# A decoder block with ternary feed-forward weights: one load queue, 16-bit turns of rounded rows, products sized by halves, new orders

**Profiler page.** The page is one execution under the profiler, slowest core; times in us unless marked ns, Lnnn a source line. Parts: engine busy times, 40 slices in busy tenths (PEclk is TensorE's granted clock), DMA queues, the critical chain, the costliest instruction groups (busy, mean ns, idle before and its releaser), DMA issues.

```text
span 133.0 us, 3327 instructions; the slowest of 8 cores (130.6 to 133.0 us)
## 1 busy us (share of the span) xinstructions
PE 110.5 (83%) x1196; PEld 79.4 (60%) x1196; DVE 91.4 (69%) x240; ACT 90.2 (68%) x190; POOL 67.8 (51%) x89
## 2 busy tenths in 40 slices
PE   0039999998999999889989989999999649986292
PEld 0029688575676778666866856865757218643170
DVE  1324691554539688995998973789999996799721
ACT  2121836649977976896596969589889855979530
POOL 5401110006856969856978846588678530253001
PEclk9999999999999999999999999999999995999959
DMA  3689689992000049900000000000000000011002
GB/s 82 106 280 296 185 261 303 334 333 101 2 5 5 5 158 170 145 5 5 2 0 5 0 5 0 0 0 10 0 0 5 0 0 0 0 43 40 0 0 79
DMA packets 5135, 9.88 MB, mean 74 GB/s; under 512 B 1280, under 2 KB 2944, under 8 KB 4608
## 3 DMA queue, kind: packets, MB, share of 16 engines
q1 hardware_dynamic: 4544, 8.86, 24.5%
q10 hardware_dynamic: 576, 0.82, 2.3%
HBM read 8.63 MB, written 1.05 MB: 73 GB/s over the span
## 4 chain that ended last, share of the span: by engine, by line
PE 57%; DVE 22%; issue 7%; DMA 5%; POOL 5%; ACT 3%; SPq 0%; DVEq 0%; POOLq 0%
PE bank L437 9%; DMA bits<-in_bits 5%; PE pair L522 5%; PE pair L480 4%; PE bank L461 3%; PE pair L539 3%; PE bank L490 3%; PE pair L545 3%; DVE cmax L1350 3%; PE bank L502 3%; DVE gate L1334 2%; PE bank L632 2%; PE pair L584 2%; PE pair L575 2%; PE pair L588 2%
## 5 line engine op out<-in xcount | busy, mean ns | idle before, releaser
L1550 POOL TENSOR_TENSOR p_lo<-p_full 128x512 f16<-128x512 f32 x32 | 34.2, 1084 | 21.8 <-ACT p_full L907 21.8
L1240 DVE TENSOR_REDUCE neg_max<-pair 128x8 f32<-128x1024 f32 x16 | 19.6, 1223 | 10.9 <-PE pair L545 10.8
L907 ACT ACTIVATE p_full<-pair 128x512 f32<-128x512 f32 x32 | 18.1, 603 | 3.7 <-PE pair L588 3.6
L1560 POOL TENSOR_TENSOR row_rstd<-row_ve,minus_half 128x1 f32<-128x1 f32 x8 | 5.2, 652 | 13.4 <-DVE row_ve L1279 11.4
L437 PE MATMUL bank<-h_t,wq 128*128 128x128 f32 x64 | 9.8, 301 | 0.5 <-ACT h_t L869 0.5
L437 PEld LDWEIGHTS bank<-h_t,wq 128*128 128x128 f32 x64 | 8.6, 209 | 1.3 <-ACT h_t L869 0.9
L885 ACT CAST stack_self<-pair 128x512 f16<-128x512 f32 x14 | 7.6, 592 | 2.3 <-PE pair L480 2.3
L430 PE MATMUL bank<-ident,h 128*128 128x128 f32 x8 | 2.1, 357 | 8.3 <-ACT ident L861 8.3
L632 PE MATMUL bank<-wo,yt 128*128 128x256 f32 x32 | 8.8, 398 | 0.0
L1513 POOL TENSOR_TENSOR rstd<-ve,minus_half 128x1 f32<-128x1 f32 x4 | 2.2, 551 | 12.8 <-DVE ve L1185 12.8
L522 PE MATMUL pair<-bits 64*128 64x512 bf16 (+1 forms) x64 | 8.0, 325 | 0.7 <-ACT stack_self L885 0.5
(11 more groups left out here) (174 smaller groups left out, 326.8 us busy)
## 6 DMA issues: line engine op xcount, KB each, us to landing
raw_gate<-in_gate SPq DMA_DIRECT2D x1, 1024.0 KB, 15.2
raw_up<-in_up SPq DMA_DIRECT2D x1, 1024.0 KB, 17.0
raw_down<-in_down SPq DMA_DIRECT2D x1, 1024.0 KB, 18.8
stack_cross<-parts_k SPq DMA_DIRECT2D x8, 128.0 KB, 5.3
ctx_t<-in_ctx_t SPq DMA_DIRECT2D x1, 512.0 KB, 9.9
wo<-in_wo SPq DMA_DIRECT2D x2, 256.0 KB, 10.5
parts_k<-k_parts SPq DMA_DIRECT2D x2, 256.0 KB, 2.4
out_x<-x SPq DMA_DIRECT2D x4, 128.0 KB, 1.7
```

What stands on the lines that cost most here:

```text
L907: nc.scalar.activation(p_full[i % NBUF][:, half * H4:(half + 1) * H4, :], per_head(bank[2 + half]), ACT.Exp).then_inc(exp_done, 1)
L1240: nc.vector.tensor_reduce(nm, pair[first][:, :, :].rearrange("p n (h t) -> p n h t", t=T), AXX, ALU.max, negate=True).then_inc(max_done, 1)
L1550: nc.gpsimd.tensor_tensor(p_lo[i % NBUF][:, own, :], p_full[i % NBUF][:, own, :], leads_of(i)[:, own, :], ALU.subtract).then_inc(pl_done, 1)
```

**Starting point.**

- median of 3 runs: 137.17 us (135.83 to 137.33)
- the profiled execution, its own time: 134.8 us
- its span on the slowest core: 133.0 us (cores 130.6 to 133.0)
- TensorE busy, matmuls: 110.5 us, 83%
- VectorE busy: 91.4 us, 69%
- ScalarE busy: 90.2 us, 68%
- GpSimd busy: 67.8 us, 51%
- chain that ended last: PE 57%, DVE 22%, issue 7%, DMA 5%, POOL 5%, ACT 3%

**Reference program.**

```python
def act_quant(x):     # for each row
    scale = 127.0 / clip(max(abs(x), axis=-1), 1e-05)
    return clip(round(x * scale), -128.0, 127.0) / scale

def weight_quant(w):  # one scale for the whole weight
    scale = 1.0 / clip(mean(abs(w)), 1e-05)
    return clip(round(w * scale), -1.0, 1.0) / scale

def bitlinear(x, w):
    return einsum('bsi,oi->bso', act_quant(x), weight_quant(w))

x = x + self_attention(layernorm(x), Wq, Wk, Wv, Wo)     # softmax(q k^T / 4) v
x = x + cross_attention(layernorm(x), ctx, mask, side, Wq, bq, Wk, bk, Wv, bv, Wo, bo)
h = layernorm(x)
x = x + bitlinear(silu(bitlinear(h, w_gate)) * bitlinear(h, w_up), w_down)
```

**Modification.**

- The first two self-attention weights are asked for on SyncE's queue right behind the first rows, the value weight behind the second rows and the table; the slice of the table that holds the identity comes alone on ScalarE's queue.
- Feed-forward rows: ScalarE writes mean - row from PSUM; VectorE takes their largest magnitude before the factor of the variance is known and multiplies it in afterwards, with the sign.
- Products of gate and up: the largest magnitude is taken for each half of 512, then for both. The scale of the output is a step of its own.
- Rounded integers: 2^14 is added beside 1.5 * 2^23, so that the lower 16 bits of the fp32 number are a bf16 pattern; TensorE turns those halves as bf16 and the reader takes them as unsigned integers less 2^14.
- The sum of the exponentials is kept from zero in place, and in self-attention alone.
- The lists of steps of all engines and USES are written anew. SIZED_BY_POOL is all zeros, so GpSimd sizes nothing.

```diff
@@ loads
             sp.dma_start(x[:, 0, :], a["x"][:, 0, :]).then_inc(x_in[0], 16)
-            sp.dma_start(bits[:, :], a["bits"]).then_inc(bits_in, 16)
+            for n in ("wq1", "wk1"):
+                sp.dma_start(w[n][:, :, :], a[n]).then_inc(w_in[n], 16)
             sp.dma_start(x[:, 1, :], a["x"][:, 1, :]).then_inc(x_in[1], 16)
+            sp.dma_start(bits[:, P:], a["bits"][:, P:]).then_inc(bits_in, 16)
+            sp.dma_start(w["wv1"][:, :, :], a["wv1"]).then_inc(w_in["wv1"], 16)
             sp.dma_start(x[:, 2:B, :], a["x"][:, 2:B, :]).then_inc(x_in[2], 16)
...
+            act.dma_start(bits[:, 0:P], a["bits"][:, 0:P]).then_inc(ident_in, 16)
             act.dma_start(pick_cols[:, :, :, :], a["pick"]).then_inc(cols_in, 16)
-            for n in ("wq1", "wk1", "wv1"):
-                act.dma_start(w[n][:, :, :], a[n]).then_inc(w_in[n], 16)
@@ turns of rounded rows and products, TensorE
+        def lower(ap):
+            return ap.bitcast(BF16).rearrange("p (n s) -> p n s", s=2)[:, :, 0]
+        def turned_integers(ap, n):
+            return ap.bitcast(U16)[:, 0:n]
-                    last = nc.tensor.transpose(out[:, kk * T:(kk + 1) * T], f_round[:, b, kk * P:(kk + 1) * P], ident[:, :])
+                    last = nc.tensor.transpose(out[:, kk * T:(kk + 1) * T], lower(f_round[:, b, kk * P:(kk + 1) * P]), bf[:, IDENT:IDENT + P])
-                    last = nc.tensor.transpose(columns("cT", b, half)[:, j * T:(j + 1) * T], c[b % 2][:, col:col + P], ident[:, :])
+                    last = nc.tensor.transpose(columns("cT", b, half).bitcast(BF16)[:, j * T:(j + 1) * T], lower(c[b % 2][:, col:col + P]), bf[:, IDENT:IDENT + P])
@@ ScalarE
+            def ffn_centred(b):
+                act.wait_ge(mv_done, b + B + 1)
+                nc.scalar.activation(f_rows[:, b, :], columns("wo", b + B), ACT.Identity, bias=row_mv[:, b + B, 0:1], scale=-1.0).then_inc(fr_centred, 1)
-                nc.scalar.activation(f_round[:, b, :], f_rows[:, b, :], ACT.Copy, bias=MAGIC, scale=row_scale[:, b:b + 1]).then_inc(fr_round, 1)
+                nc.scalar.activation(f_round[:, b, :], f_rows[:, b, :], ACT.Copy, bias=MAGIC + TURNING, scale=row_scale[:, b:b + 1]).then_inc(fr_round, 1)
-                nc.scalar.activation(cc, cc, ACT.Copy, bias=MAGIC, scale=cmax[:, b, 3:4]).then_inc(c_round, 1)
+                nc.scalar.activation(cc, cc, ACT.Copy, bias=MAGIC + TURNING, scale=cmax[:, b, 3:4]).then_inc(c_round, 1)
@@ VectorE
-                link(dve, nc.vector.tensor_scalar(l_safe[n % 2][:, :], y_sum[n % 2][:, :, DH], 1e-9, None, ALU.max), y_step, n + 1)
-                nc.vector.reciprocal(l_inv[n % 2][:, :], l_safe[n % 2][:, :]).then_inc(l_ready, 1)
+                sums = y_sum[n % 2][:, :, DH]
+                if not is_cross(u):
+                    link(dve, nc.vector.tensor_scalar(sums, sums, 1e-9, None, ALU.max), y_step, n + 1)
+                nc.vector.reciprocal(l_inv[n % 2][:, :], sums).then_inc(l_ready, 1)
...
+            def ffn_size(b):
+                dve.wait_ge(fr_centred, b + 1)
+                nc.vector.tensor_reduce(act_inv[:, b:b + 1], f_rows[:, b, :], AXX, ALU.max, apply_absolute_value=True).then_inc(fr_size, 1)
             def ffn_rows(b):
                 n, one = FR * b, slice(b, b + 1)
+                dve.wait_ge(rs_ready, b + B + 1)
+                dve.wait_ge(fr_size, b + 1)
+                link(dve, nc.vector.tensor_scalar(amax[:, one], act_inv[:, one], row_rstd[:, b + B:b + B + 1], 1e-5, ALU.mult, ALU.max), fr_step, n + 1)
+                link(dve, nc.vector.reciprocal(act_inv[:, one], amax[:, one]), fr_step, n + 2)
+                nc.vector.tensor_scalar(row_scale[:, one], act_inv[:, one], row_rstd[:, b + B:b + B + 1], -QMAX, ALU.mult, ALU.mult).then_inc(fr_scaled, 1)
-                link(dve, normed(b + B, f_rows[:, b, :]), fr_step, n + 1)
-                link(dve, nc.vector.tensor_reduce(act_inv[:, one], f_rows[:, b, :], AXX, ALU.max, apply_absolute_value=True), fr_step, n + 2)
...
+            def product_size(b, j):
+                products_ready(dve, b, j)
+                nc.vector.tensor_reduce(csize[:, b, j:j + 1], c[b % 2][:, j * HALF:(j + 1) * HALF], AXX, ALU.max, apply_absolute_value=True).then_inc(c_sized, 1)
             def product_range(b):
...
+                link(dve, nc.vector.scalar_tensor_tensor(out=cmax[:, b, 0:1], in0=csize[:, b, 0:1], scalar=csize[:, b, 1:2], in1=prod_scale[:, one],
+                                                         op0=ALU.max, op1=ALU.mult), q_step, n + 1)
-                link(dve, nc.vector.tensor_reduce(cmax[:, b, 0:1], c[b % 2][:, :], AXX, ALU.max, apply_absolute_value=True), q_step, n + 1)
@@ the last steps of VectorE's list
             gated(3, 0)
             gated(3, 1)
+            output_scale(1)
             products(3, 1)
+            product_size(3, 0)
+            product_size(3, 1)
             product_range(3)
             round_products()
+            output_scale(2)
             turned_products()
+            output_scale(3)
             last_output()
```

The start of TensorE's list, as it was and as it is:

```diff
 turn_rows(0), queries(0), keys(0), turn_rows(1), picks("q1", 0),
-self_values(0), picks("k1", 0), queries(1), turn_rows(2), plain_scores(0, 0), keys(1), queries(2)
+picks("k1", 0), keys(1), queries(1), turn_rows(2), plain_scores(0, 0), plain_scores(0, 1), keys(2)
```

More of the change, by code:

```diff
@@ L91 @@
 USES = (
[L92 to L99, removed]
[4 rows of a table removed]
-    ("turned", 6, 0), ("pv", 5, 1), ("plain", 7, 0), ("turned", 6, 1), ("fT", 0), ("plain", 7, 1), ("gate", 0, 0), ("yT", 5),
[5 rows of a table removed]
-    ("down", 3),
[8 rows of a table added]
+    ("turned", 3, 1), ("q2", 1), ("nmT", 4), ("wo", 2), ("wsum", 1), ("pv", 3, 0), ("pick", "q2", 1), ("turned", 4, 0),
[10 rows of a table added]
 )
@@ L194, in build @@
         y_rest, y_sum = sb("y_rest", [P, H8, VW], F32), [sb(f"y_sum{j}", [P, H8, VW], F32) for j in range(2)]
-        l_safe, l_inv = [sb(f"l_safe{j}", [P, H8], F32) for j in range(2)], [sb(f"l_inv{j}", [P, H8], F32) for j in range(2)]
+        l_inv = [sb(f"l_inv{j}", [P, H8], F32) for j in range(2)]
         y, yt = [sb(f"y{j}", [P, D], F32) for j in range(2)], [sb(f"yt{j}", [P, KT, T], F32) for j in range(2)]
@@ L718, in _ @@
             plain_scores(0, 0)
-            keys(1)
+            plain_scores(0, 1)
+            keys(2)
+            picks("k1", 1)
+            turn_rows(3)
             queries(2)
[L721 to L729, removed]
+            self_values(0)
             turn_max(0)
             keys(3)
-            picks("k1", 1)
+            picks("q1", 1)
             turned_scores(0, 0)
+            self_values(1)
             plain_scores(1, 0)
-            self_values(2)
+            cross_keys(0)
+            picks("k1", 2)
+            weighted_values(0, 0)
             turned_scores(0, 1)
@@ L754, in _ @@
             cross_values(1)
+            picks("q1", 3)
             turned_scores(2, 0)
+            turn_query_rows(0)
+            weighted_values(1, 1)
             plain_scores(3, 0)
-            weighted_values(1, 1)
-            turn_query_rows(0)
+            cross_queries(0)
+            self_values(3)
+            plain_scores(3, 1)
             turned_scores(2, 1)
-            plain_scores(3, 1)
-            cross_queries(0)
+            turn_y(1)
+            weighted_values(2, 0)
+            picks("q2", 0)
             sum_sizes(0)
-            turn_y(1)
+            project(1)
             turn_max(3)
-            weighted_values(2, 0)
-            project(1)
-            picks("q2", 0)
             weighted_values(2, 1)
+            plain_scores(4, 0)
             turned_scores(3, 0)
-            sum_sizes(1)
[L771 to L776, removed]
+            turn_query_rows(1)
+            turn_y(2)
+            plain_scores(4, 1)
+            turned_scores(3, 1)
+            cross_queries(1)
+            turn_max(4)
+            project(2)
+            sum_sizes(1)
             weighted_values(3, 0)
-            turn_max(4)
-            cross_queries(1)
+            picks("q2", 1)
             turned_scores(4, 0)
-            picks("q2", 1)
+            plain_scores(5, 0)
             weighted_values(3, 1)
-            sum_sizes(2)
-            plain_scores(5, 0)
             turned_scores(4, 1)
@@ L809, in _ @@
             turned_scores(6, 1)
+            plain_scores(7, 1)
             turn_ffn_rows(0)
-            plain_scores(7, 1)
+            weighted_values(6, 0)
+            turn_y(5)
             gates(0, 0)
-            turn_y(5)
-            weighted_values(6, 0)
+            ups(0, 0)
             turn_max(7)
             project(5)
+            weighted_values(6, 1)
             gates(0, 1)
-            weighted_values(6, 1)
-            ups(0, 0)
             turned_scores(7, 0)
+            turn_y(6)
             ups(0, 1)
-            turn_y(6)
+            project(6)
             turned_scores(7, 1)
+            weighted_values(7, 0)
             turn_ffn_rows(1)
-            project(6)
```

(253 more changed lines are left out.)

201 lines of the change are left out of this document (76 added, 125 removed), and 27 rows, old and new, of the table USES.

**Predicted.** TensorE was taken to bound the kernel from first projection to feed-forward part, a VectorE-TensorE chain the last 20 us. The terms 2.0 + 0.9 + 0.5 + 0.1 + 1.3 = 4.8 us gave 137.2 to 132.4 us, range 129.6 to 135.4.

**Outcome.** Faster: a run takes 6.5% less time than it did.

The changed kernel takes 126.72 us (median of 4 runs, 126.14 to 128.92) where the kernel before, run beside it, takes 136.5 us (134.95 to 137.33). The ratio is 0.9346, with a 95% interval from 0.9248 to 0.9443. Medians and ranges of times are over all executions of a kernel, while ratios and their intervals leave out the executions in which a group of cores ran slower than usual, so the two can differ a little.

A forecast was written before the change was run, and what follows sets the result against it.

The forecast's parts named there:

- earlier tiles and all new orders together: Savings of earlier tiles only partly on the path, dropped sum check, less TensorE work and new orders: 1.3 us.
- The start: First turn starts at about 6 us instead of 8.3, by fetching the identity alone and weights behind first rows: 2.0 us.
- The 16-bit turns: Last tile's four turns per half, fp32 at 1.31 us against 0.33 us for eight bf16 products: about 0.9 us gained.
- The feed-forward rows: In the last 20 us, normalised rows (0.56 us) leave the chain as ScalarE centres them: 0.5 us gained.
- the last sizes: Last tile's product sizes, 1.23 us in one piece: both halves still stand behind the last product, so nothing gained.
- The way to a slower end: New orders stall TensorE 4 us over eight attention units, later loads 2.5 us: near 138.9 us; slower by over 1%, chance 0.05.

**Why the prediction was too cautious.**

**The main cause.** The new orders of the last third, where attention units and feed-forward tiles run side by side, carry most of the gain, and they were forecast to bring next to nothing: the whole forecast was 4.8 us, and the kernel became 9.8 us faster. With the new steps and loads kept and all lists in their old order (and the PSUM table with them) the kernel took 133.9 us; with the old order only from the first feed-forward rows on, 133.6 us; with all of it new, 126.7 us (span of the median core 129.95, 129.5 and 124.05 us). So the orders are worth 7.2 us, 5.8% by the ratios. (What the parts are worth depends on each other, so the numbers below do not add up to 9.8 us.) The forecast gave earlier tiles and all new orders together 1.3 us. That is the step that failed. It was a remainder set without a row behind it, although the profile before showed that VectorE, which leads most of the chain from 98 us on, had a hole there (3.11 us busy of 5 between 110 and 115 us), which ended with the last attention unit's projection.

**What the orders do there.** Two things.
- They keep the granted clock of TensorE at 2.4 GHz, or near it (a mean of 0.986 to 1.0 over the span on the eight cores, after 0.949 to 0.974). Under the old late order TensorE waited in pieces (2.33 us busy of 5 between 100 and 105 us) and then ran at 1.2 GHz, just when it was needed: the last projection took 1.91 us instead of 1.10. With 84 products that nobody reads (fillers) put into such waits, and no other change, the clock stayed full and the time fell from 133.6 to 131.3 us (the span of the median core from 129.5 to 127.4 us; in no execution do the two overlap). The Trainium skill, "TensorE: Matmul & The Clock Gate", section "What's actually happening", has the array's clock set by how busy TensorE has lately been, at 1.2 or 2.4 GHz; by that rule fillers that compute nothing should keep it up, and the trace agrees, with a granted clock of 0.50 without them and 1.00 with them between 105 and 110 us.
- They shorten the waits of VectorE. From 87 us to the last rounding VectorE is idle for 2.5 us in the kernel after, for 4.2 before, and for 4.0 with the old late order, with the fillers and without them (medians of eight cores). At the full clock the kernel with fillers still begins the last rounding 2.5 us later than the kernel after (121.2 against 118.7 us), and 1.5 us of that are these waits. Its whole distance to the kernel after, 4.6 us by the medians and 3.4 by the median core, is more than that, and the rest is not traced. Nor is it settled which of the moved steps do it: the last unit's five steps brought forward alone, in the kernel before, made it 0.9% slower; the turns of the first products then came later, and the last projection fell into a stretch of low clock (2.05 us instead of 1.09).

The Trainium skill, "Perfetto Trace Analysis", section "Optimization Strategy", says that a kernel with several regimes may gain when they are interleaved. Both versions here do: the last attention projection runs among the feed-forward tiles, at 112.66 us before and at 106.26 us after. How they do it decided the result.

**The start: the size held.** The forecast took 2.0 us from an identity of its own and weights behind the first rows. With the old loads put back the kernel took 128.65 us, 1.9 us more. The first matmul moved from 8.31 to 5.41 us on the slowest cores, from 6.99 to 5.54 us by the medians of eight. So the 8.3 us from which the forecast started was one late core, and the 2.0 us came near because it allowed less than the full move.

**The 16-bit turns: the term was mis-sized.** 0.9 us was forecast from 1.31 us for eight fp32 turns against 0.33 us for eight bf16 products. With fp32 turns in the new kernel the time was 126.89 us, no difference that shows; from the last rounding to the last step the 16-bit turns save 0.37 us (2.71 against 3.08 us on every core), but the kernel with fp32 turns began the last rounding 0.5 us earlier, for which the runs give no reason. The 1.31 us had been read in a stretch with a lowered clock (0.66 between 125 and 130 us): at the full clock eight fp32 turns took 1.04 us, in that kernel and in the one with the old steps and the new orders. Eight bf16 turns took 0.63 us, and not the 0.33 us of a product that reads only 64 rows and runs in a dense stream.

**The feed-forward rows, and the last sizes.** That both halves are sized behind the last product held: they take 1.28 us together, as the one step of 1.23 us did. But it was not for nothing: from the first size to the rounding the kernel after takes 2.57 us, the kernel before 1.95 us. Of this, 0.37 us is the step that joins the two sizes, 0.58 us long beside a GpSimd addition, where the step in its place before took 0.21 us. Centring on ScalarE (0.5 us forecast) was not run alone. All new steps together are worth 4.5 us under the new orders (131.17 us without them), while new steps and new loads together brought 0.8% (2.0 us by the medians) under the old orders. So the forecast added up terms that depend on each other. A reading that fits, but that no run tests by itself: only under the new orders does VectorE set the pace in the last third, so only there does it pay that it has 2.7 us less to do (91.4 to 88.7 us). The clock takes part, at 0.68 between 105 and 110 us without the new steps and 1.00 with them.

**The end.** From the last rounding to the last step the time fell from 5.09 to 2.72 us. The forecast looked at the turns there and not at the two down products behind them. The third tile's product now runs while VectorE sizes the last one. Put back behind the last turns, as the only change, it made the kernel 2.8 us slower. On the slowest core the last stretch grew by 1.9 us: 0.25 us for its own place, as the cores with a full clock show (2.96 against 2.71 us), and 1.6 us for the clock. The rest of the 2.8 us is not accounted for.

**The way to a slower end did not come.** The forecast's strongest way to lose was that the new orders and the longer load queue would stall TensorE. Between 60 and 80 us TensorE was busy for 19.97 of 20 us in the kernel after and 18.94 us in the kernel before, and in the kernel after none of its waits between the first matmul and 60 us ended directly with a load.

**What to carry to other kernels.**

Before a remainder such as "new orders" gets a small number, look at the stretch in which no engine is busy all the time: here the order was the largest term there, and cheaper steps paid little until it was changed. Read the granted clock beside each duration: a matmul that is needed after a wait may cost nearly twice its time (1.84 and 1.92 us here instead of 1.04), and independent products, or even useless ones, put into the wait kept the clock up. When the slowest of eight cores sets the time, a schedule under which the clock falls on some cores only costs the whole fall, even if half of the cores keep it.

**What the runs showed of the hardware that was not expected.**

The same schedule at the same moment left some cores at the full clock and others not. With one down product moved, TensorE waited 1.94 us ahead of the last turns on cores 4 and 5 alike; the two down products that follow took 1.04 us each on core 4, and 1.84 and 1.92 us on core 5.

One VectorE step, which multiplies two columns of one number for each row, took between 0.21 and 1.32 us in the kernel after. At its longest, VectorE's row and then GpSimd's are (start us, us, instruction):

```profile
102.92 1.32 DVE L1359 SCALAR_TENSOR_TENSOR prod_scale<-amax,prod_col 128x1 f32<-128x1 f32 x1
```

```profile
102.95 1.27 POOL L1636 TENSOR_TENSOR c<-c,gate 128x512 f32<-128x512 f32 x1 [0.52 <-ACT c L996]
```

It ends with GpSimd's product (104.24 and 104.22 us). The Trainium skill, "SBUF — State Buffer", section "Who interferes with whom", states that a VectorE instruction with two SBUF inputs contends with a GpSimd one that reads SBUF; this row agrees. In the kernel before, the same step took 0.97 us from 107.15 us, beside a GpSimd product from 106.83 to 108.10 us. It also meets the chain that sets the end: the step that joins the two sizes of the last products takes 0.21 us elsewhere, and ends here with GpSimd's addition (119.04 and 119.02 us):

```profile
118.46 0.58 DVE L1385 SCALAR_TENSOR_TENSOR cmax<-csize,prod_scale 128x1 f32<-128x1 f32 x1
```

```profile
118.30 0.72 POOL L1640 TENSOR_TENSOR x<-x,out_rows 128x256 f32<-128x256 f32 x1 [1.19 <-ACT out_rows L1013]
```
